# Where TensorE's operands begin within a 512-byte line: a two-layer graph network in float32 halves

## The edit

Only the order and padding of buffers in the partitions; no instruction is added or taken away. Counting from the start of `ws_hi`, modulo 512 bytes, the declarations give:

| buffer | role in TensorE | before | after |
|---|---|---|---|
| ws_hi, ws_lo | streamed | 0 | 0 |
| w1_hi, w1_lo | held, 512 bytes of a partition | 384 | 0 |
| w2_hi, w2_lo | streamed, 2,048 bytes | 384 | 0 |
| g, u, hid (hi and lo) | held or streamed | 0 | 0 |
| h | held or transposed | 384 | 0 |
| rows.xr, rows.select of layer 0 | held, streamed | 32 | 0 |
| rows.xr, rows.select of layer 1 | held, streamed | varied | 0 |
| ident, node_iota | streamed, constant | 64 | 64 |

```diff
@@ the last of the buffers of the whole kernel
         rounds_sb = sb("rounds_sb", [128, 1], I32)
+        top, bg_col = sb("top", [128, 2], F32), sb("bg_col", [128, KC], F32)
+        index, entry0 = sb("index0", [128, 1], I32), sb("more0_entry", [128, 2], I32)
@@ layer 1's buffers
             res1 = [res1[3], res1[2], res1[0], res1[1]]
+            sb("line_rest1", [128, 64], F32, layer1)
+
+            def tiles_of(n, k, dt):
+                return [sb(f"rows1_{i}_{n}", [128, k], dt, layer1) for i in range(TILES + 1)]
+
+            xr1, select1 = tiles_of("xr", D, F32R), tiles_of("select", BN, F32R)
+            tiles1 = list(zip(tiles_of("x", XW, F32), tiles_of("y", D, F32), xr1, select1))
             index1 = [sb(f"index1_{i}", [128, 1], I32, layer1) for i in range(TILES)]
-            tiles1 = [[sb(f"rows1_{i}_{n}", [128, k], dt, layer1)
-                       for n, k, dt in (("x", XW, F32), ("y", D, F32), ("xr", D, F32R), ("select", BN, F32R))]
-                      for i in range(TILES + 1)]
@@ behind h0
-        nodes = Nodes("nodes0", layer0, 0)
-        prt, qidx, rank = (sb(n, [EP, EJ], F32, layer0) for n in ("prt", "qidx", "rank"))
-        ...
-        root, y2, deg = (sb(n, [P, NB * J], F32, layer0) for n in ("root", "y2", "deg"))
-        top = sb("top", [128, 2], F32, layer0)
-        bg_col = sb("bg_col", [128, KC], F32, layer0)
@@ ahead of the first of the halves
-            with ExitStack() as at:
-                gcn_t = sb("gcn_t", [128, KC, D], F32, at)
-            res = sb("res0", [P, J, XW], F32, layer0)
@@ behind the halves
-            index = sb("index0", [128, 1], I32, layer0)
             ...
             rows = Rows("rows0", layer0, True)
-            outs = Nodes("outs0", layer0, 1)
-            more = Rounds("more0", layer0, x, Rows("more_rows0", layer0, True, rows))
+            with ExitStack() as at:
+                gcn_t = sb("gcn_t", [128, KC, D], F32, at)
+            res = sb("res0", [P, J, XW], F32, layer0)
+            nodes, outs = Nodes("nodes0", layer0, 0), Nodes("outs0", layer0, 1)
+            prt, qidx, rank = (sb(n, [EP, EJ], F32, layer0) for n in ("prt", "qidx", "rank"))
+            ...
+            root, y2, deg = (sb(n, [P, NB * J], F32, layer0) for n in ("root", "y2", "deg"))
+            more = Rounds("more0", layer0, x, Rows("more_rows0", layer0, True, rows), entry0)
```

More of the change, by code:

```diff
@@ L344, in load_rounds @@
             return engine.value_load(rounds_sb[0:1, 0:1], min_val=0, max_val=MAXR - 1)
-        nodes = Nodes("nodes0", layer0, 0)
-        prt, qidx, rank = (sb(n, [EP, EJ], F32, layer0) for n in ("prt", "qidx", "rank"))
-        with ExitStack() as at:
-            iota_p, iota_q = (sb(n, [EP, k], F32, at) for n, k in (("iota_p", P), ("iota_q", NB * J)))
-        root, y2, deg = (sb(n, [P, NB * J], F32, layer0) for n in ("root", "y2", "deg"))
-        top = sb("top", [128, 2], F32, layer0)
-        bg_col = sb("bg_col", [128, KC], F32, layer0)
         weights = [(w_self, ws_whole[:, :, :], ws_hi[:, :, :], ws_lo[:, :, :])]
@@ L421, in build_program @@
             rows = Rows("rows0", layer0, True)
-            outs = Nodes("outs0", layer0, 1)
-            more = Rounds("more0", layer0, x, Rows("more_rows0", layer0, True, rows))
+            with ExitStack() as at:
[3 more added lines that the diff above has]
+            prt, qidx, rank = (sb(n, [EP, EJ], F32, layer0) for n in ("prt", "qidx", "rank"))
+            with ExitStack() as at:
+                iota_p, iota_q = (sb(n, [EP, k], F32, at) for n, k in (("iota_p", P), ("iota_q", NB * J)))
+            root, y2, deg = (sb(n, [P, NB * J], F32, layer0) for n in ("root", "y2", "deg"))
+            more = Rounds("more0", layer0, x, Rows("more_rows0", layer0, True, rows), entry0)
             out_bank = [layer0.enter_context(nc.psum_tensor(f"out_bank{j}", [128, 512], F32)) for j in range(J)]
```

## The computation

```python
h = relu(layernorm(x))
out = h @ W_self + b_self
for r in range(3):
    agg = segment_sum(h[src] * (edge_type == r)[:, None], dst)
    out += relu((h + agg) @ W1[r] + b1[r]) @ W2[r] + b2[r]
x = x + out
h = relu(layernorm(x))
x = x + (norm_adjacency(h @ W_gcn) + b_gcn) @ W_dense + b_dense   # W_gcn @ W_dense is fused in the kernel
```

## The kernel as it stood

| what | value |
|---|---|
| time, median of 3 | 1976.03 us (1975.43 to 1976.55) |
| the profiled execution | 1975.86 us, span 1974.3 us |
| TensorE (PE) busy | 1939.1 us, 98% of the span, 8592 matmuls |
| VectorE / ScalarE / GpSimd busy | 1413.2 / 835.8 / 357.0 us |
| matmuls of `first` (hid_bank, g with w1) | 3 x 960, of them 3 x 48 with 272 columns |
| matmuls of `second` (out_bank, w2) | 3 x 936 with hid, 3 x 12 with g |
| matmuls with ws (out_bank) | 3 x 476 with g, 3 x 156 with u |
| share of the chain that ended last | PE 94%, DVE 4%, ACT 1% |
| mean granted TensorE clock | 0.994 |

### One profiled run, no edit

One profiled execution on the slowest core, in us unless ns is written; L12 is line 12 of the kernel. 1 busy time (PEld: TensorE's weight loads), 2 busy tenths in 40 slices (PEclk: granted clock), 3 DMA queues, 4 the chain that ended last, 5 costly groups with the idle time before them and its releaser, 6 DMA issues.

```text
span 1974.3 us, 26704 instructions
## 1 busy us (share of the span) xinstructions
PE 1939.1 (98%) x8592; PEld 1580.1 (80%) x8592; DVE 1413.2 (72%) x2771; ACT 835.8 (42%) x1408; POOL 357.0 (18%) x385
## 2 busy tenths in 40 slices
PE   7899999999999999999999999999999998999999
PEld 5678888888888888888888888888888887888887
DVE  6876676766767767667676677776767775888886
ACT  4434343343443433434334343343443445566553
POOL 1101101011010110110101101011010113755552
PEclk8999999999999999999999999999999999999999
DMA  4301202012011010210201201102021014455553
GB/s 178 115 10 66 72 7 72 30 44 71 7 72 67 12 69 7 72 70 8 72 25 50 72 7 72 47 27 72 9 72 59 8 37 161 131 186 171 174 164 115
DMA packets 67830, 137.36 MB, mean 70 GB/s; under 512 B 7227, under 2 KB 7243, under 8 KB 67424
## 3 DMA queue, kind: packets, MB, share of 16 engines
q1 hardware_dynamic: 58038, 115.34, 16.4%
q0 software_dynamic: 9600, 20.59, 3.7%
q10 hardware_dynamic: 42, 0.02, 0.0%
HBM read 104.76 MB, written 42.17 MB: 74 GB/s over the span
## 4 chain that ended last, share of the span: by engine, by line
PE 94%; DVE 4%; ACT 1%; issue 0%; DMA 0%; SPq 0%; POOL 0%; DVEq 0%; POOLq 0%; ACTq 0%
PE out_bank L273 18%; PE out_bank L275 18%; PE out_bank L274 18%; PE hid_bank L273 11%; PE hid_bank L275 11%; PE hid_bank L274 11%; PE sum_bank L1158 3%; PE sum_bank L1292 1%; PE hid_bank L1292 1%; PE hid_bank L1285 1%; PE sum_bank L1285 1%; DVE w_lo L382 1%; PE out_bank L1321 1%; DVE ht L867 0%; DVE hid_lo L899 0%
## 5 line engine op out<-in xcount | busy, mean ns | idle before, releaser
L273 PE MATMUL hid_bank<-g_hi,w_hi 128*128 128x512 f32 (+1 forms) x960 | 375.3, 391 | 3.6 <-issue 2.4
L899 DVE TENSOR_TENSOR hid_lo<-hid_bank,hid_hi 128x512 fp32r<-128x512 f32 x236 | 163.0, 691 | 298.4 <-ACT hid_hi L706 249.2
L273 PE MATMUL out_bank<-w_hi,hid_hi 128*128 128x512 f32 x936 | 370.9, 396 | 4.6 <-DVE hid_lo L899 2.6
L275 PE MATMUL hid_bank<-g_hi,w_lo 128*128 128x512 f32 (+1 forms) x960 | 374.0, 390 | 0.0
L274 PE MATMUL hid_bank<-g_lo,w_hi 128*128 128x512 f32 (+1 forms) x960 | 373.4, 389 | 0.0
L275 PE MATMUL out_bank<-w_hi,hid_lo 128*128 128x512 f32 x936 | 369.3, 394 | 0.0
L274 PE MATMUL out_bank<-w_lo,hid_hi 128*128 128x512 f32 x936 | 368.6, 394 | 0.0
L702 ACT ACTIVATE hid_bank<-hid_bank,b_col 128x512 f32<-128x512 f32 x240 | 157.5, 656 | 268.6 <-PE hid_bank L275 267.5
L590 POOL COPY index<-slots_sb 128x1 int32 (+1 forms) x60 | 11.2, 186 | 1328.6 <-DVE rows_xr L182 1300.3
L696 ACT ACTIVATE g_hi<-sum_bank 128x512 fp32r<-128x512 f32 x240 | 141.2, 599 | 248.8 <-DVE sum_bank L886 248.7
L273 PEld LDWEIGHTS hid_bank<-g_hi,w_hi 128*128 128x128 f32 x960 | 181.0, 189 | 45.0 <-issue 3.3
(11 more groups left out here) (203 smaller groups left out, 2629.0 us busy)
## 6 DMA issues: line engine op xcount, KB each, us to landing
mid<-res SPq DMA_DIRECT2D x19, 1032.0 KB, 4.6
res<-mid SPq DMA_DIRECT2D x19, 1032.0 KB, 6.3
h<-in_x SPq DMA_DIRECT2D x19, 1024.0 KB, 7.2
res<-in_x SPq DMA_DIRECT2D x19, 1024.0 KB, 5.2
out<-res SPq DMA_DIRECT2D x19, 1024.0 KB, 4.7
w_whole<-in_L_gnn_W SPq DMA_DIRECT2D x6, 1024.0 KB, 13.7
dense_first<-in_L_gnn_W_dense SPq DMA_DIRECT2D x1, 1024.0 KB, 7.8
ws_whole<-in_L_gnn_W_self SPq DMA_DIRECT2D x1, 1024.0 KB, 10.1
```

The costliest lines, as they stand in the source:

```text
L273: pe.matmul(bank, s_hi, m_hi, start=start, stop=False)
L275: return pe.matmul(bank, s_lo, m_hi, start=False, stop=stop)
L899: dve.tensor_tensor(lo, hid_bank[s % 2][:, 0:BN], hi.bitcast(F32), ALU.subtract)\
```

## Timing with the edit

The kernel now needs 1.6% less time.

The changed kernel takes 1944.7 us (1944.13 to 1946.07, 6 runs), the kernel before 1975.97 us in the same comparison: a ratio of 0.9844, 95% interval 0.9831 to 0.9857, or 31 us less. The profiled execution has a span of 1943.2 us, where the one before had 1974.3.

A forecast was written before the change was run, and what follows sets the result against it. TensorE was taken to bound the kernel; 20.6 us from w1 and w2 and about 1 us from gathered rows gave about 1954.5 us, moved to 1958 us for caution, 8 times in 10 between 1949 and 1976 us.

The forecast's parts named there:

- TensorE sets the end, and only the distance of its starts counts: Layer 0: TensorE never stands still, one matmul starts per 231 ns, and no other engine has to become faster.
- The matmuls with w1 and w2 would go at the pace of those with ws: 5724 matmuls, at 231.7 ns where read, may go at the 228.1 ns of ws once w1 and w2 are moved.
- The size of that step: Matmuls affected by moving w1 and w2: 5724 x 3.6 ns = 20.6 us less.
- Nothing for the matmuls with ws: Stretches with ws, both operands at place 0: their 228.1 ns was the pace to be reached, with no gain counted.
- The gathered rows, predicted at 1 us: Roughly 470 sums of gathered rows, at place 32 or varied places, pace 230 ns: add about 1 us of gain.
- The 3.5 us taken off for the quiet end of a block: ws stretches at a block's end may run better as other engines use memory less: 1954.5 us raised to 1958.
- An operand that straddles a line: Matmuls with w1 and w2, 384 bytes into a line: straddling, held or streamed, may cost the 3.6 ns difference.
- More meetings of the engines on one place, 1980 us: Strongest rival: VectorE and transfers set the pace; shared places meet more, 0.5 ns on 8592 matmuls; chance of slower 0.06.

## Looking back

### Why the prediction had the direction and missed the size

**The main cause.** Before the change, the operand that TensorE holds and the one that it streams began 128 bytes apart, modulo 256, in the matmuls with w1 and w2. Each of these then took 232 ns from start to start; with both operands at one place it takes 227. With w1, w2 and h alone put back out of step the kernel took 1979.8 us, with everything shifted together to another place 1945.9 us; the changed kernel takes 1944.7 and the one before took 1976.0. With w1 alone put back, the matmuls with w1 took 233 ns again and the kernel 1967.9 us.

**TensorE sets the end, and only the distance of its starts counts: right.** TensorE's busy time fell by 31.5 us (1939.1 to 1907.6) and the time by 31; the granted clock was 1.00 in the middle of layer 0 both times, which is the 2.4 GHz level.

**The matmuls with w1 and w2 would go at the pace of those with ws: right.** All three now go at about 227 ns (226.7, 227.2 and 226.8 in the mean of the trace).

**The size of that step: wrong, and this put the time below the range.** The prediction gave 3.6 ns to each of 5724 matmuls, 20.6 us. The term measured 5.1 ns: the means over the whole trace went from 232.0 and 232.1 ns to 226.7 and 227.2, so 5.3 x 2880 + 4.9 x 2844 = 29 us. The pace to be reached had been read from two stretches of 24 matmuls with ws, at 228.1 ns. But the first of the two followed matmuls with w2, and the slow pace ran on into it: its first eight took 231 ns each, the next 15 took 227.3. Read from the ninth on, it would have given 231.7 - 227.3 = 4.4 ns, and 25 us. The rest is in both samples: the 24 matmuls read as the slow pace were 0.3 ns faster than the mean of the trace, and these 15 were 0.3 ns slower than the mean that w1 and w2 reached.

**Nothing for the matmuls with ws: wrong.** They went from 227.8 to 226.8 ns: 1.0 x 1896 = 1.9 us. Three quarters of them are in layer 0, where no matmuls at 232 ns stand ahead of them any more; with w1, w2 and h put back they took 227.5 ns again. Those of layer 1 stayed at 226.8 ns in that run, so their part, 0.4 us, came from what else the change moved, and which buffer it was is not shown. The gathered rows, predicted at 1 us, are of that size: 230.6 ns before, 228.4 after, for about 470. But their own places are not the reason that counts most, as they took 230.0 ns at their new places with w1, w2 and h put back. In sum, 29 + 1.9 + 1 is 32 us, and 31 to 31.5 were measured.

**The 3.5 us taken off for the quiet end of a block: wrong, and of the wrong sign.** The prediction held back 3.5 us of the gain, in case the stretches with ws had a better pace only because the other engines use the memory less there. The stretches with ws had no such advantage: they were slower (228.1 ns) than what w1 and w2 reach now (226.7 and 227.2), under the same work of VectorE and the transfers as before. So no part of the gain had to be taken off. The three terms together, 8.6 us for w1 and w2, 1.9 us for ws and these 3.5 us, come to 14 us; forecast and measured time are 13 us apart.

**An operand that straddles a line: wrong as a reason.** The prediction took the slow pace for the cost of an operand that runs over the edge of a 512-byte line. Counted in real addresses w1 and w2 began exactly on a 512-byte line before, and straddle lines now that they are faster. With all operands on line starts the kernel took 1945.9 us, no less than with all of them 128 bytes in. The places 384 and 0 of the table and the prediction were counted from `ws_hi`, which itself lies 128 bytes into a line; only their difference meant something. The direction came from the two paces read in the trace. That the wrong reason called for the same change was luck: "at the start of a line", counted from `ws_hi`, happened to be the same as "at the place of the other operand".

**More meetings of the engines on one place, 1980 us: did not happen.** The prediction's strongest rival was that buffers which now share a place would get in each other's way. No buffer at a shared place cost anything that can be seen: VectorE is busy 1411.7 us instead of 1413.2, ScalarE 835.0 instead of 835.8.

**What stays open.** Why the difference costs is not shown. The Trainium skill, in "TensorE: Matmul & The Clock Gate", section "Step-by-step: what each phase is for", says that TensorE has two independent read ports to the memory, one for the streamed operand and one for the held one, and that loading the next weights takes no read bandwidth from the running matmul. The trace agrees that the two overlap: a load of 128 held columns is shown with 188 ns inside a distance of 227. That they then get in each other's way when their places differ would fit all runs, against the second half of that statement, and none of them shows it directly. Within a stretch all matmuls have operands at the same two places, so the runs don't tell either whether a matmul's streamed operand must agree with its own held one or with the one that is loaded meanwhile for the next. The Trainium skill, in the same page's section "Back-to-back issue gap", gives N / 2.4 + 2.5 ns as the gap of a single matmul, 216 ns at 512 columns, and about 131 ns for a stream of weight loads and matmuls of 512 columns. The pace measured here with the best placement, at a granted clock of 1.00, is 226.7 ns; it differs from both, and the measurement decides. What makes up the 11 ns over the first figure was not looked for. Nor is it explained why w1, w2 and h put back at place 0 in the changed kernel took 4 to 5 us more than the kernel before, nor why the slow pace runs on.

### What to carry to other kernels

Where TensorE never stands still and its matmuls are a few ns apart from a better stretch of the same trace, compare where the held and the streamed operand of each begin: in this kernel 64 or 128 bytes of difference cost 5 to 6 ns on a float32r matmul of 512 columns (2 to 3%), 256 bytes cost nothing, and it was free whether all began at place 0 or at 128. Other differences, widths and types were not tried. Move both operands of all neighbouring matmuls to one place modulo 256, not to a line start: with w1 and g at one place and w2 and hid at another, 64 bytes on, a third of the cost stayed (1955.9 us). And take a target pace from the end of a stretch, not from its beginning, since what went before may still weigh on it.

### What the runs showed of the hardware

- Where the two operands of a matmul begin in a partition, against each other, bears on TensorE's pace: 227 ns from start to start where held and streamed operand are 0 or 256 bytes apart (modulo 512), 232 to 233 where they are 64 or 128 bytes apart.
- The slow pace outlasts its cause: behind a stretch with unequal places, the first seven to ten matmuls with equal ones took 231 to 232 ns each, by the means over four traces, before the pace went to 227.
- Two groups of matmuls, each with equal places but 64 bytes from each other, alternating every twelve, took 227.5 and 229.9 ns.
- The durations shown of single weight loads hardly differ (189 and 188 ns), nor does the busy share of TensorE (98% both times): only the distance of the starts, or the number of matmuls in a fixed window, shows this cost.
